# A decoder layer in float32: low halves, bias sums and normalising products on VectorE in place of GpSimd

## The edit

All low halves are subtracted on VectorE (`split_lo_mine`, `lo_engine` is gone), as are the sum of position bias and mask (`make_bias`), the product of probabilities and reciprocal sums (`normalise`), one rotary product and one residual sum. GpSimd keeps the powers of the layer norms. ScalarE copies the turned queries out of PSUM (`qT_out`), between the two high halves of an output matrix. The sums of the feed-forward weights are spread otherwise. The rings of halves are counted without the matrices that are multiplied whole, and TensorE waits for the context only after the products of own_q and own_kv.

```diff
--- before.py
+++ after.py
...
@@ -72,13 +71,18 @@
 MATRICES = matrix_order()
 NUMBER = {m: n for n, m in enumerate(MATRICES)}
 NM = len(MATRICES)
+
+WHOLE_UNITS, WHOLE_QUERIES = (0,), ()
+WHOLE = sorted([NUMBER[("own_q", 0)], NUMBER[("own_kv", 0)]] + [NUMBER[UNITS[u]] for u in WHOLE_UNITS] + [NUMBER[("query", i)] for i in WHOLE_QUERIES])
+SPLITS = [m for m in range(NM) if m not in WHOLE]
+PLACE = {m: n for n, m in enumerate(SPLITS)}
 PROJECTED = [m for m in MATRICES if m[0] in ("key", "value", "query")]
 
 
 def split_during(m):
 
     catch_up = NUMBER[UNITS[CATCH_UP]]
-    return [n for n in (m + 2, m + 3) if n >= WHOLE and (n == m + 2 if m < catch_up else n == m + 3 or m == catch_up)]
+    return [n for n in (m + 2, m + 3) if n in PLACE and (n == m + 2 if m < catch_up else n == m + 3 or m == catch_up)]
 
 
 def pieces_during(m, where):
@@ -108,31 +112,16 @@
 CATCH_UP = 5
 TURN_QUERY_ROWS_AT = at(FILL[0][0] - 1, IN)
 LOAD_MASK_AFTER, LOAD_POS_AFTER, BIAS_AFTER = 6, 7, 10
-SUMS_AFTER, SUMS = {8: 3, 9: 2}, 1
+SUMS_AFTER, SUMS_BEFORE, SUMS = {10: 1, 11: 3, 12: 3}, 3, 1
 LOAD_BASES_AFTER = 10
 WARM_START, WARM_ROWS, WARM_END = 9, 4, 6
 PRING = 3
 
 
 
-GPSIMD_BOTH = [NUMBER[UNITS[u]] for u in range(4, 9)] + [NUMBER[("out", NG - 2)]]
-
-
-def lo_engine(m, half):
-    if m <= WHOLE:
-        return "v"
-    return "g" if m in GPSIMD_BOTH or half == 1 else "v"
-
-
-def hi_count(m, half):
-
-    return 2 * (m - WHOLE) + half + 1
-
-
-def lo_count(m, half):
-
-    who = lo_engine(m, half)
-    return sum(lo_engine(n, h) == who for n in range(WHOLE, m + 1) for h in range(2) if (n, h) <= (m, half))
+def split_count(m, half):
+
+    return 2 * PLACE[m] + half + 1
 
 
 def decoder_layer(nc, d, out):
@@ -222,13 +211,14 @@
         s_pos = [sem(f"pos_loaded{i}") for i in range(2)]
         s_stored = sem("out_stored")
         s_hi = sem("hi_made")
-        s_lo = {e: sem(f"lo_made_{e}") for e in "vg"}
+        s_lo = sem("lo_made")
         s_used = sem("matrix_used")
         s_fill, s_identB, s_causal, s_madd, s_valid, s_ones = (sem(n) for n in ("eps_filled", "identB_made", "causal_made", "mask_made", "valid_made", "ones_made"))
         s_chi, s_clo = sem("context_hi"), sem("context_lo")
         s_ln = [sem(f"ln{i}_steps") for i in (1, 2, 3)]
         s_rstd = [sem(f"ln{i}_rstd") for i in (1, 2, 3)]
         s_rms = sem("rms_made")
+        s_rows = sem("query_rows_copied")
         s_rturn, s_rhi, s_rlo = sem("rows_turned"), sem("rows_hi"), sem("rows_lo")
         s_qcopy, s_kvcopy, s_rot1, s_rot2, s_rotq, s_krot = (sem(n) for n in ("own_q_copied", "own_kv_copied", "rotate_cos", "rotate_sin", "q_rotated", "k_rotated"))
         s_qhi, s_qlo, s_khi, s_klo = (sem(n) for n in ("own_q_hi", "own_q_lo", "own_k_hi", "own_k_lo"))
...
@@ -254,13 +244,14 @@
 
         def piece(t, ring, m, half):
             w = width(m) // 2
-            return t[:, m % ring, half * w:(half + 1) * w]
+            slot = m if ring == "raw" else PLACE[m]
+            return t[:, slot % (RAW if ring == "raw" else SPLIT), half * w:(half + 1) * w]
 
         def wait_hi(eng, m, half):
-            eng.wait_ge(s_hi, hi_count(m, half))
+            eng.wait_ge(s_hi, split_count(m, half))
 
         def wait_lo(eng, m, half):
-            eng.wait_ge(s_lo[lo_engine(m, half)], lo_count(m, half))
+            eng.wait_ge(s_lo, split_count(m, half))
 
         def unit_matrix(u):
             return NUMBER[UNITS[u]]
...
@@ -338,70 +333,29 @@
 
             @block.gpsimd
             def _(pool):
-                def split_lo_mine(m):
-                    for half in range(2):
-                        if lo_engine(m, half) == "g":
-                            wait_hi(pool, m, half)
-                            nc.gpsimd.tensor_tensor(piece(split_lo, SPLIT, m, half), piece(raw, RAW, m, half),
-                                                    piece(split_hi, SPLIT, m, half).bitcast(F32), ALU.subtract).then_inc(s_lo["g"], 1)
-
                 def power(out_col, in_col, ready, count, done):
                     pool.wait_ge(ready, count)
                     nc.gpsimd.tensor_tensor(out_col, in_col, eps_pow[:], ALU.pow).then_inc(done, 1)
 
-                def make_bias(i):
-                    pool.wait_ge(s_pos[i % 2], 16 * (i // 2 + 1))
-                    if i >= 2:
-                        pool.wait_ge(s_added, i - 1)
-                    nc.gpsimd.tensor_tensor(bias[:, i % 2], pos[:, i % 2], madd[:].unsqueeze(1).to_broadcast([P, GH, P]), ALU.add).then_inc(s_bias, 1)
-
-                def normalise(i):
-                    pool.wait_ge(s_rval, i + 1)
-                    nc.gpsimd.tensor_tensor(xprobs[:, i % 2], xprobs[:, i % 2], rval[:, i, :].unsqueeze(2).to_broadcast([P, GH, P]), ALU.mult).then_inc(s_xnorm, 1)
-
                 nc.gpsimd.memset(eps_pow[:], -0.5).then_inc(s_fill, 1)
                 pool.wait_ge(s_fill, 1)
                 power(rstd[:, 0:1], var_eps[:, 0:1], s_ln[0], 3, s_rstd[0])
-                for m in range(FIRST_QUERY):
-                    if MATRICES[m] == ("own_q", 0):
-                        pool.wait_ge(s_qcopy, 1)
-                        nc.gpsimd.tensor_tensor(rot1[:, 0:SH, :], qk[:], cos.unsqueeze(1).to_broadcast([P, SH, HD]), ALU.mult).then_inc(s_rot1, 1)
-                    if MATRICES[m] == ("own_out", 0):
-                        power(rstd[:, 1:2], var_eps[:, 1:2], s_ln[1], 4, s_rstd[1])
-                        power(rms[:, 1:2], mean_square[:, 1:2], s_ln[1], 6, s_rms)
-                    if unit_of(m) == BIAS_AFTER:
-                        pool.wait_ge(s_madd, 1)
-                        make_bias(0)
-                        make_bias(1)
-                    for n in split_during(m):
-                        split_lo_mine(n)
-                split_lo_mine(NUMBER[("query", 1)])
-                split_lo_mine(unit_matrix(FILL[1][0]))
-                for i in range(1, NG + 1):
-                    if i + 1 < NG:
-                        split_lo_mine(NUMBER[("query", i + 1)])
-                    if i < NG:
-                        normalise(i - 1)
-                    if i + 1 < NG:
-                        make_bias(i + 1)
-                    split_lo_mine(NUMBER[("out", i - 1)])
-                    if i == 2:
-                        pool.wait_ge(s_ln[1], 7)
-                        nc.gpsimd.tensor_tensor(resid[:], x1[:], norm[:], ALU.add).then_inc(s_resid, 1)
+                power(rstd[:, 1:2], var_eps[:, 1:2], s_ln[1], 4, s_rstd[1])
+                power(rms[:, 1:2], mean_square[:, 1:2], s_ln[1], 6, s_rms)
                 power(rstd[:, 2:3], var_eps[:, 2:3], s_ln[2], 7, s_rstd[2])
 
 
             @block.scalar
             def _(act):
                 def split_hi_mine(m, halves=(0, 1)):
-                    for half in halves:
+                    for half in halves if m in PLACE else ():
                         if m < HALVES and half == 0:
                             act.wait_ge(s_first[m], 16)
                         else:
                             act.wait_ge(s_raw[m % RAW], 16 * (m // RAW + 1))
-                        if m >= SPLIT:
-                            act.wait_ge(s_used, m - SPLIT + 1)
-                        nc.scalar.activation(piece(split_hi, SPLIT, m, half), piece(raw, RAW, m, half), ACT.Copy).then_inc(s_hi, 1)
+                        if PLACE[m] >= SPLIT:
+                            act.wait_ge(s_used, SPLITS[PLACE[m] - SPLIT] + 1)
+                        nc.scalar.activation(piece(split_hi, "split", m, half), piece(raw, "raw", m, half), ACT.Copy).then_inc(s_hi, 1)
 
                 def rows_hi(n, hi):
                     act.wait_ge(s_rturn, n)
@@ -427,6 +381,12 @@
                         act.wait_ge(s_qt, i - 1)
                     nc.scalar.activation(qbuf[:, i % 2, :], projection_bank(NUMBER[("query", i)]), ACT.Copy).then_inc(s_qout, 1)
 
+                def qT_out(i):
+                    act.wait_ge(s_qt, i + 1)
+                    if i >= 1:
+                        act.wait_ge(s_xscore, i)
+                    nc.scalar.activation(xqT[:], kTurnPS, ACT.Copy).then_inc(s_qTout, 1)
+
                 def exps(i):
                     act.wait_ge(s_xmax, i + 1)
                     for h in range(GH):
...
@@ -476,9 +436,8 @@
                         for n in range(NWIN // DC):
                             act.wait_ge(s_qturn, n + 1)
                             nc.scalar.activation(qT[0:WROWS, n * DC:(n + 1) * DC, :].rearrange(flat), ownQT_PS[n][0:WROWS, :], ACT.Copy, scale=HD ** -0.5).then_inc(s_qT, 1)
-                            if n == 0:
-                                split_hi_mine(m + 2, (0,))
-                        split_hi_mine(m + 2, (1,))
+                        for n in split_during(m):
+                            split_hi_mine(n)
                     if u == 1:
                         act.wait_ge(s_kturn, 2)
                         for h in range(2):
...
@@ -499,6 +461,7 @@
 
                 queries_out(0)
```

(79 more changed lines are left out.)

## What the kernel has to compute

```python
# x, ctx: 128 x 512 per core; self-attention 32 heads of 16, 8 key/value heads, rotary
x = x + self_attention(layernorm(x), w_qkv, w_o)

# cross-attention: 32 heads of 128; w_q, w_k, w_v: 4096 x 512, w_out: 512 x 4096
hidden = layernorm(x)
h = hidden * rsqrt(mean(hidden ** 2) + 1e-5) * ln_weight
q, k, v = h @ w_q.T, ctx @ w_k.T, ctx @ w_v.T
score = where(mask, q @ k.T + position_bias, -inf)       # per head, 128 x 128
attn = where(mask, softmax(score), 0) @ v
x = x + hidden + attn @ w_out.T

# feed-forward: bases 4 x 512 x 512 int8, alphas 4 x 512 x 1
x = x + layernorm(x) @ sum(alphas * bases, axis=0).T
```

## Baseline

| | before |
|---|---|
| time, three executions | 206.59, 207.11, 214.26 us; median 207.11 |
| span of the profiled execution, slowest core | 204.9 us (the cores 195.7 to 204.9) |
| TensorE matmul busy | 171.9 us, 84% |
| VectorE busy | 147.1 us, 72% |
| ScalarE busy | 108.0 us, 53% |
| GpSimd busy | 130.8 us, 64% |
| HBM traffic over the span | 40.5 MB, 198 GB/s |

### Its profile

The page is one execution under the profiler, slowest core; times in us unless marked ns, Lnnn a source line. Parts: engine busy times, 40 slices in busy tenths (PEclk is TensorE's granted clock), DMA queues, the critical chain, the costliest instruction groups (busy, mean ns, idle before and its releaser), DMA issues.

```text
span 204.9 us, 2532 instructions; the slowest of 8 cores (195.7 to 204.9 us)
## 1 busy us (share of the span) xinstructions
PE 171.9 (84%) x870; PEld 138.5 (68%) x870; DVE 147.1 (72%) x183; ACT 108.0 (53%) x206; POOL 130.8 (64%) x63
## 2 busy tenths in 40 slices
PE   7489899999963999904999917999698989899794
PEld 7435576789843988703888706888486867787674
DVE  3013958572598039989659999999989889847872
ACT  4111896999540028560076438387475857286410
POOL 1002042999993008483999938979999999979000
PEclk9958999999698569995899996999999999999999
DMA  5998999898659902628248985578759675000001
GB/s 156 211 271 231 261 345 320 243 312 294 213 195 253 371 2 80 253 93 291 106 136 266 390 333 210 141 277 210 253 171 329 214 259 203 2 0 2 0 3 51
DMA packets 8365, 40.71 MB, mean 199 GB/s; under 512 B 1184, under 2 KB 1568, under 8 KB 4512
## 3 DMA queue, kind: packets, MB, share of 16 engines
q1 hardware_dynamic: 8352, 40.55, 60.7%
HBM read 40.28 MB, written 0.26 MB: 198 GB/s over the span
## 4 chain that ended last, share of the span: by engine, by line
DVE 40%; PE 38%; issue 8%; ACT 7%; DMA 4%; POOL 2%; SPq 1%; DVEq 0%; POOLq 0%
DVE split_lo L532 16%; DVE wsum L628 7%; PE psum L886 5%; PE psum L793 5%; PE psum L794 5%; PE psum L795 5%; PE psum L800 4%; DMA ctx<-in_ctxT 4%; PE psum L1029 3%; PE psum L824 3%; DVE xprobsT L616 2%; DVE head_lo L620 2%; DVE wsum L625 2%; ACT head_hi L440 1%; DVE attn L726 1%
## 5 line engine op out<-in xcount | busy, mean ns | idle before, releaser
L345 POOL TENSOR_TENSOR split_lo<-raw,split_hi 128x1024 fp32r<-128x1024 f32 x37 | 95.8, 2611 | 27.6 <-ACT split_hi L404 27.6
L404 ACT ACTIVATE split_hi<-raw 128x1024 fp32r<-128x1024 f32 x64 | 64.3, 1062 | 3.4 <-DMA raw<-in_query 2.5
L532 DVE TENSOR_TENSOR split_lo<-raw,split_hi 128x1024 fp32r<-128x1024 f32 x27 | 47.9, 1780 | 3.1 <-ACT split_hi L404 3.1
L793 PE MATMUL psum<-split_hi,cT_hi 128*128 128x512 f32 x60 | 27.5, 458 | 8.3 <-DVE val L584 7.9
L794 PE MATMUL psum<-split_lo,cT_hi 128*128 128x512 f32 x60 | 25.5, 424 | 0.0
L795 PE MATMUL psum<-split_hi,cT_lo 128*128 128x512 f32 x60 | 25.4, 423 | 0.0
L356 POOL TENSOR_TENSOR bias<-pos,madd 128x512 f32<-128x512 f32 x8 | 17.7, 2221 | 3.6 <-DVE madd L731 3.6
L793 PEld LDWEIGHTS psum<-split_hi,cT_hi 128*128 128x128 f32 x60 | 12.6, 210 | 10.9 <-DVE val L584 8.3
L628 DVE SCALAR_TENSOR_TENSOR wsum<-bases,alphas,wsum 128x512 f32<-128x512 int8 x12 | 17.0, 1435 | 0.0
L433 ACT ACTIVATE xprobs<-xprobs,xnmax 128x128 f32<-128x128 f32 x32 | 12.4, 391 | 6.0 <-DVE xnmax L599 6.0
L886 PE MATMUL psum<-vones,probsT 128*128 128x18 f32 x64 | 10.7, 321 | 5.0 <-DVE probsT L565 5.0
(11 more groups left out here) (132 smaller groups left out, 342.1 us busy)
## 6 DMA issues: line engine op xcount, KB each, us to landing
raw<-in_query SPq DMA_DIRECT2D x8, 1024.0 KB, 5.6
raw<-in_out SPq DMA_DIRECT2D x8, 1024.0 KB, 5.1
raw<-in_key SPq DMA_DIRECT2D x6, 1024.0 KB, 7.4
raw<-in_value SPq DMA_DIRECT2D x6, 1024.0 KB, 6.0
raw<-in_key SPq DMA_DIRECT2D x4, 512.0 KB, 9.7
raw<-in_value SPq DMA_DIRECT2D x4, 512.0 KB, 10.8
pos<-in_pos SPq DMA_DIRECT2D x8, 256.0 KB, 5.0
raw<-in_own_q SPq DMA_DIRECT2D x2, 512.0 KB, 6.4
```

The source lines that it names most:

```text
L345: nc.gpsimd.tensor_tensor(piece(split_lo, SPLIT, m, half), piece(raw, RAW, m, half), piece(split_hi, SPLIT, m, half).bitcast(F32), ALU.sub ...
L404: nc.scalar.activation(piece(split_hi, SPLIT, m, half), piece(raw, RAW, m, half), ACT.Copy).then_inc(s_hi, 1)
L532: nc.vector.tensor_tensor(piece(split_lo, SPLIT, m, half), piece(raw, RAW, m, half), piece(split_hi, SPLIT, m, half).bitcast(F32), ALU.sub ...
L793: nc.tensor.matmul(dst, lhs_hi, rhs_hi, start=first, stop=False)
```

## A guess before measuring

It took stretched VectorE instructions and TensorE's waits for them to bound the stage up to 112 us, VectorE's in-order work the tail: 207.1 - 9 - 2 - 3 + 3 - 1, about 195 us, range 188 to 203.

## On the chip

Slower: a run takes 3.0% more time than it did.

The changed kernel takes 213.2 us (median; 212.2 to 213.7) against 206.9 us before: 1.030 times as long, 95% interval 1.026 to 1.034. It is slower.

What follows compares the result with a forecast made beforehand.

Steps and rivals of the forecast that it cites:

- VectorE's instructions return to their least: VectorE with GpSimd nearly silent: 64 low halves at 1.21 us, weight sums at 0.74; busy about 164 us, from 147.
- TensorE's two long waits come from stretched VectorE instructions: Before the tail: TensorE's waits of 5.0 us (transposed probabilities) and 7.9 us (copied value) follow from VectorE instructions stretched beside GpSimd.
- The stage ahead of the loop wins 14 us: Up to 112 us: 9 us off by two waits and low clock, 2 by the context's wait, 3 by stretched sums.
- TensorE's clock recovers: From 56 to 100 us: the low clock, 0.81 on average, should shrink with the two waits, within 9 us off.
- The loop costs 3 us, and the end gives 1 back: Some six tail steps cost +0.4 us each, +3 with ScalarE's waits; at the end a product falls, 1 us off.
- What sets the loop's step: In each tail step, VectorE's work in order takes about 9.9 us, against the present period of 9.5.
- The other side: VectorE in order loses 2 us in six steps, 1 in twelve earlier units: about 216 us; chance of slower 0.05.

## Review

### Why the prediction was wrong

The main cause is a ring of waits between two engines that each work in order. With all low halves on VectorE, every maximum of the self-attention stood behind a low half, while ScalarE made that half's high part behind the exponentials of the step before. A round took 4.0 to 5.1 us, VectorE idled 2.2 to 2.6 us of most, and the first half of the attention was written at 66.0 us instead of 49.3 on the same core. With only ScalarE's order turned, high half ahead of exponentials, the changed kernel took 198.6 us instead of 213.2 (mean of two executions; the median of all four is 201.6), and on the slowest core VectorE's wait for high halves was 2.6 us instead of 17.0. That is shown, since no work was added, removed or given to another engine. The same turn in the kernel before left the first half of the attention where it was, at 49.8 to 52.1 us; it gained 3.5 us there, with fewer late cores, which in the profiled execution of the kernel before are the two with a low half of 7 us; the changed kernel has no such low halves.

Point by point:

- **VectorE's instructions return to their least.** Right. All 64 low halves took 1.21 to 1.23 us (before up to 6.97), the weight sums 0.75 (before up to 2.97). VectorE was busy 157.5 us where about 164 was foreseen; a part of the difference is that its other stretched instructions gave back 5 us and not 3.
- **TensorE's two long waits come from stretched VectorE instructions.** Right. On core 1 before, a product of 2.84 us (0.75 after) and a low half of 3.36 us (1.21 after) stood ahead of the copied value for which TensorE waited 7.1 us; after, that wait was 1.9 us. The wait of 5.0 us for the transposed probabilities was that of a core with a low half of 7 us; on core 1 it was 1.1 us.
- **The stage ahead of the loop wins 14 us** (9 by the two long waits and the clock, 2 by the context, 3 by the sums). Wrong: this is the step that failed. The loop began at 119.2 us on the slowest core, where it had begun at 119.8; on most cores it began 5 us later than before. The 14 us were there to be won: with ScalarE's order turned, the slowest core began the loop at 106.3 us, 13.5 us earlier than before, and the time of 198.6 us lies inside the predicted range. The sum put the new waits of VectorE for ScalarE in this stage at nothing and never followed one round of the ring: exponentials 1.0, high half 1.0, low half 1.2, maximum 0.6 and often a copy, 4 us and more in series, for 2.4 us of VectorE's work in a round without the copies of keys and values. Those waits came to 17.0 us on the slowest core.
- **TensorE's clock recovers.** Wrong for the same reason. The granted clock was 0.81 from 28.8 to 66 us (a mean of stretches at 2.4 and at 1.2 GHz), with TensorE busy 28.8 of 37.2 us, and 1.00, all at 2.4 GHz, over the same stage with the order turned and TensorE busy 22.9 of 23.0. Over the prediction's own stretch, 56 to 100 us on the slowest core, it was 0.81 before, 0.75 after and 0.92 with the order turned.
- **The loop costs 3 us, and the end gives 1 back.** Right in kind, too small: +5.9 us on the slowest core (4.6 to 6.1 over the cores) from its first bias addition to the end. The step of 10.06 us against 9.49 is close to the 9.9 foreseen; from the fourth bias addition to the eighth the steps cost 1.7. The larger part, 4.0 us on the slowest cores, fell in the first three steps (28.2 to 32.2 us), where VectorE's busy time rose from 27.5 to 29.3 us and its idle time from 0.7 to 2.9. The gain at the end did not come: from the last bias addition to the last VectorE instruction 17.8 us before and 18.0 after.
- **What sets the loop's step.** VectorE's amount of work, as the prediction had it: with the sums of bias and mask made for 4 of 128 columns only, VectorE had 0.52 us less to do and the step fell by 0.52 us, to 9.53.
- **The other side**: VectorE in order, losing 1 us in each of twelve units and 2 us in each of six steps of the loop where its waits can't be filled; 216 us, with a chance of 0.05 for any slower outcome. It named the kind of loss. That 216 lies near the measured 213.2 is in part luck: it put 12 us into the loop, which lost 5.9, and spread the other 12 over all units, where the loss was about 2 us per maximum over eight maxima of the self-attention. The ring could be seen ahead: the order of both engines' lists stands in the kernel.

The measured 6.3 us is thus: a ring that costs 13 us by the start of the loop (11.5 of them up to the first half of the attention on core 1), a stage that without it would have won 13.5 us on the slowest core, and a loop 5.9 us longer. With only the low halves ahead of the loop given back to GpSimd the kernel took 206.9 us, equal to before. It carries the loop's loss and still ends level, because its stage ahead of the loop ended some 5 us earlier than before on the median core; not all of that was traced.

The Trainium skill, GPSIMD Engine Reference, Key points, says that GpSimd shares its SBUF interfaces with VectorE, with contention for VectorE instructions in a 2-port performance mode or with two SBUF inputs. The traces agree: a low half, with both inputs in SBUF, went from 1.21 to as much as 6.97 us beside GpSimd's work, while copies out of PSUM took 0.68 us in either kernel. The reciprocal product of 128x4, with one SBUF tensor and a column of factors, was stretched too, to 2.17 us from 0.23; which of the two conditions it meets, no run here shows.

### What to carry to other kernels

Before moving work onto an engine, write down for each stage the order of both engines' lists and follow one full round of who waits for whom. An engine that is half idle in the total can still stand in every round, and a producer's output that depends on nothing in the ring belongs ahead of the ring's own work. When such a move loses, look for alternating waits of equal length on two engines before undoing it: here the turn of one pair of instructions made a loss of 3% (213.2 us against 206.9) a gain of 4% (198.6).

A busy-time sum is a fair guide only where the engine is nearly always busy, as in this loop (9.4 of 10.06 us); in a stage where VectorE is busy 21 us of 37 it does not tell the length.

### What was not expected of the hardware

- One VectorE instruction beside GpSimd's work can be delayed for several times its own length: 6.97 and 7.00 us for a low half of 1.21 us on two cores of the kernel before, while others had at most 3.5 us. The two late cores set the time of all eight. What differs is when GpSimd pauses. On core 3 GpSimd made low halves without a gap from 34.94 to 63.08 us; VectorE's low half started at 57.19 and ended at 64.16, 1.08 us after them. On core 1 GpSimd's row ended at 57.57 us, with a pause of 0.49 us, and VectorE's low half, started at 55.63, ended at 58.65, again 1.08 us after. So without a pause this instruction took 4 us more, and core 3 began the loop 6 us later than core 1.
- A little GpSimd work in a loop can cost more than it takes over: with the bias sums and products put back on GpSimd, its 3.7 us per step made VectorE busier by 0.63 us although about 1.2 us had been taken off it, and the step rose from 10.06 to 10.64 us.
